# A four-layer mixture kernel: second experts' blocks ordered by row with weights streamed, sums kept in SBUF, third experts scattering finished rows

### What does this kernel compute?

```python
def _moe(x, ...):                                   # layer 2
    probs = jax.nn.softmax(xf @ w_gate + b_gate, axis=-1)
    top_p, top_i = jax.lax.top_k(probs, K)          # K = 2
    for e in range(E):                              # E = 8
        mask = active.any(axis=0)
        indices = jnp.where(mask, jnp.cumsum(mask) - 1, -1)
        h = jax.nn.gelu(sel @ w_fc[e] + b_fc[e], approximate=True)
        eo = h @ w_fcproj[e] + b_fcproj[e]
        out = out.at[indices].add(eo * rp)          # rows of out are shared by the experts
...
def _L3_xattn_ref(query, key, value, mask, ...):    # the last attention
    Q = query @ Wq.T + bq; K = key @ Wk.T + bk; V = value @ Wv.T + bv
    weights = jax.nn.softmax(jnp.where(m, Q @ K.T / sqrt(d_k), -inf), axis=-1)
    return weights @ V
...
def _L3_ffn_ref(x, Wr, W1, W2):                     # the third experts
    probs = jax.nn.softmax(t @ Wr, axis=-1)
    idx, pmax = jnp.argmax(probs, axis=-1), jnp.max(probs, axis=-1)
    kept = pos < cap
    h = jax.nn.relu(jnp.einsum('ecd,edf->ecf', ein, W1))
    eout = jnp.einsum('ecf,efd->ecd', h, W2)
    comb = jnp.where(kept[:, None], eout[flat], t)
    return comb * jnp.where(kept, pmax, 1)[:, None]
x = x + jnp.tanh(g_xattn[3]) * _L3_xattn_ref(_layernorm(x), ctx, ctx, mask, ...)
x = x + jnp.tanh(g_ffn[3]) * _L3_ffn_ref(_layernorm(x), ...)
```

### What was edited?

The planning phase, the phase that stored the sums and the last gather are no longer phases of their own. Blocks of the second experts go by row group, with the experts in turn inside each row group (blocks 0 to 7 are experts 0 to 7 of the first rows), and each expert's weights have semaphores of their own; the plan and the last attention's weight products are worked out inside this phase. The last attention reads `x` from the sums in SBUF, stores `x` plus the gated normalized row as the output of every token, and scatters rows of 514 values (normalized row, token number, factor, `x`) where there were 256. It also issues the loads of the third experts' first weights, and its engines have new orders. The third experts form the finished row from these values and scatter it straight to the output. The orders of the attention's steps and further lines of the same kind are cut.

```diff
+ROW3 = 2 * D + 2
...
-    sync.dma_start(scratch['moe_x3'][b * SPARE_ROWS:(b + 1) * SPARE_ROWS, :].rearrange("(p j) w -> p j w", j=2),
-                   k['zeros'][0:SPARE_ROWS // 2, 0:D].unsqueeze(1).broadcast_to([SPARE_ROWS // 2, 2, D])
+    sync.dma_start(scratch['moe_x3'][b * SPARE_ROWS:(b + 1) * SPARE_ROWS, :].rearrange("(p j) (h w) -> p (j h) w", j=2, h=2),
+                   k['zeros'][0:SPARE_ROWS // 2, 0:ROW3 // 2].unsqueeze(1).broadcast_to([SPARE_ROWS // 2, 4, ROW3 // 2])
...
-def phase_plan_two(nc, a, k, scratch, K2, prefetch):
...
+RING = 5
+EARLY_ROWS = 7
...
-def load_experts_two(nc, queue_a, queue_b, a, scratch, X):
-
-    for e in range(E):
-        queue_a.dma_start(X['w_fc'][:, e, :, :], a['L2_ffn_w_fc'][e].rearrange("(c p) n -> p c n", p=P)
-                          ).then_inc(X['fc_in'], 16)
-        queue_b.dma_start(X['w_out'][:, e, :, :], a['L2_ffn_w_fcproj'][e].rearrange("(c p) n -> p c n", p=P)
-                          ).then_inc(X['out_in'], 16)
...
+                for name, src in (('Wq3', 'L3_xattn_Wq'), ('Wk3', 'L3_xattn_Wk')):
+                    sync.dma_start(raw[name][:, :, :], a[src].rearrange("(c p) n -> p c n", p=P)
+                                   ).then_inc(m.sem('raw_in'), 16)
+                load_weights_of(0)
+                sync.wait_ge(m.sem('planned'), 3)
+                for group in (B // TOGETHER - 2, B // TOGETHER - 1):
+                    sync.wait_ge(*sent(k, group))
+                sync.wait_ge(m.sem('tail_zeroed'), 16 * E)
+                sync.wait_ge(k['zeroed'], 16 * (B + 1))
+                load_rows(0)
+                load_rows(1)
+                sync.dma_start(b_out[:, :, :], a['L2_ffn_b_fcproj'].partition_broadcast(P)).then_inc(m.sem('b_out_in'), 16)
+                sync.dma_start(acc[:, 0:EARLY_ROWS, :], base[:, 0:EARLY_ROWS, :]).then_inc(m.sem('acc_in0'), 16)
+                for e in range(1, E):
+                    load_weights_of(e)
+                    if e + 1 < RING:
+                        load_rows(e + 1)
+                sync.dma_start(acc[:, EARLY_ROWS:NJ, :], base[:, EARLY_ROWS:NJ, :]).then_inc(m.sem('acc_in1'), 16)
+                for j in range(RING, NBLK):
+                    load_rows(j)
...
+                pe.matmul(plan_ps[:, 0:E], k['ones'][0:T, 0:P], k['counted'][:, B // TOGETHER % 2, :], start=True,
+                          stop=True).then_inc(m.sem('counted'), 1)
+                pe.wait_ge(m.sem('raw_in'), 32)
+                for o in range(KD):
+                    for c in range(KD):
+                        mm = pe.matmul(wps[:, o * D:(o + 1) * D], raw['Wq3'][:, c, o * P:(o + 1) * P],
+                                       raw['Wk3'][:, c, :], start=(c == 0), stop=(c == KD - 1))
+                mm.then_inc(m.sem('products'), 1)
...
+                        pe.wait_ge(m.sem(f'out_in{j}'), 16)
+                        w = lambda f: w_out[:, j, f, :]
...
+                    done(v.tensor_tensor(filled[:, :].rearrange("p (r e) -> p r e", e=E),
+                                         count[:, :].unsqueeze(1).broadcast_to([P, NJ, E]),
+                                         iota[:, :].unsqueeze(2).broadcast_to([P, NJ, E]), ALU.is_gt))
+                    done(v.tensor_tensor_scan(upto[:, :], ones224[:, :], filled[:, :], 0.0, ALU.mult, ALU.add))
+                    done(v.tensor_scalar(filled[:, :], upto[:, :], place[:, 0:1], None, ALU.is_le))
+                    done(v.tensor_reduce(cell_of[:, :], filled[:, :], AX.X, ALU.add))
+                    v.tensor_scalar(upto[:, 0:NBLK], k['ident'][:, 0:NBLK], cell_of[:, 0:1], None, ALU.mult
+                                    ).then_inc(m.sem('cell_diagonal'), 1)
+                    v.wait_ge(m.sem('cells_spread'), 1)
+                    done(v.tensor_copy(cells[:, :], plan_ps[:, E:E + NBLK]))
+                    done(v.tensor_scalar(row_of[:, :], cells[:, :], 1.0 / E, -7.0 / 16.0, ALU.mult, ALU.add))
+                    done(v.tensor_scalar(row_of[:, :], row_of[:, :], MAGIC, None, ALU.add))
+                    done(v.tensor_scalar(row_of[:, :], row_of[:, :], -MAGIC, None, ALU.add))
+                    done(v.scalar_tensor_tensor(expert_of[:, :], row_of[:, :], -float(E), cells[:, :], ALU.mult, ALU.add))
+                    done(v.tensor_scalar(over[:, :], cells[:, :], CELLS - 0.5, float(E * PLACES // BLK), ALU.is_gt,
+                                         ALU.mult))
+                    done(v.scalar_tensor_tensor(block_of[:, :], expert_of[:, :], float(PLACES // BLK), row_of[:, :],
+                                                ALU.mult, ALU.add))
+                    v.tensor_tensor(block_i[:, :], block_of[0:1, :], over[0:1, :], ALU.max).then_inc(m.sem('planned'), 1)
...
-def phase_combine_two(nc, k, scratch, acc):
-    NJ = TOKENS // BLK
-
-    with ExitStack() as stack:
-        m = Machine(nc, stack, 'combine2')
-        parts, w = 4, NJ // 4
-        with nc.Block() as block:
-            @block.sync
-            def _(sync):
-                for j in range(parts):
-                    sync.dma_start(scratch['x3'][j * w * P:(j + 1) * w * P, :].rearrange("(j p) d -> p j d", p=P),
-                                   acc[:, j * w:(j + 1) * w, :]).then_inc(m.sem('x3_out'), 16)
-                sync.wait_ge(m.sem('x3_out'), 16 * parts)
...
+def x4_of(L, b):
+
+    return L['row'][:, b, D + 2:ROW3]
+
+
+def u4_of(L, b):
+
+    return L['row'][:, b, 0:D]
+
+
+def pieces_of(b):
+
+    p = b * T % BLK
+    first = BLK - p if BLK - p < T else T // 2
+    return ((0, first, p, b * T // BLK), (first, T, (p + first) % BLK, (b * T + first) // BLK))
...
-    sync.dma_start(L['x'][:, b, :], scratch['x3'][b * T:(b + 1) * T, :]).then_inc(h.sem(f'x_in{h.lane}'), 16)
+    for lo, hi, p, j in pieces_of(b):
+        sync.dma_start(x4_of(L, b)[lo:hi, :], L['acc'][p:p + hi - lo, j, :]).then_inc(h.sem(f'x_in{h.lane}'), 16)
     wait_past(sync, h, 'e3_attended', FOUR_DEPTH)
     sync.dma_start(L['ctx'][:, h.lane, :, :], a['ctx_1024'][b].rearrange("(c p) d -> p c d", p=SC)
                    ).then_inc(h.sem(f'ctx_in{h.lane}'), 16)
+    if b in (16, 18, 20, 22):
+        e = (b - 16) // 4
+        if b % 4 == 0:
+            load_w1(sync, a, L['experts'], e)
+        else:
+            load_w2(sync, a, L['experts'], e)
...
-    sync.wait_ge(*h.at('o3_normed'))
-    sync.dma_start(scratch['moe_y3'][E * CAP + b * T:E * CAP + (b + 1) * T, :], L['u'][:, b, :]
-                   ).then_inc(h.sem('u_out'), 16)
+    sync.wait_ge(*h.at('o3_final'))
+    sync.dma_start(L['out'][b], own(L, h, 'o3_final')).then_inc(h.sem(f'final_out{h.par}'), 16)
...
+    v.wait_ge(*h.at('o3_normed'))
+    if h.batch >= 2:
+        v.wait_ge(*h.paired('final_out', 2))
+    v.scalar_tensor_tensor(own(L, h, 'o3_final'), u4_of(L, h.batch), k['gate'][0:T, 7:8], x, ALU.mult, ALU.add
+                           ).then_inc(h.sem('o3_final'), 1)
...
+GROUPS = ((0, 8), (8, 16), (16, 24), (24, 28), (28, 30), (30, 31), (31, 32))
...
+                              L['row'][:, b, :], None).then_inc(k['pool_dma']['scattered1'], 16)
...
-        't3.0 t3.7 t3.2 t3.5 t3.6 t3.1 t3.4 t3.3 t3.8 t3.9 o3.0 t3.10 o3.1 o3.2 t3.11 t3.12 o3.3 o3.4 t3.13 '
...
+        't3.0 t3.1 t3.2 t3.3 t3.4 t3.5 t3.6 t3.7 t3.8 o3.0 t3.9 o3.1 t3.10 o3.2 t3.11 o3.3 t3.12 o3.4 t3.13 '
...
-        'q3.0 q3.1 q3.2 q3.3 q3.0 q3.1 q3.4 q3.5 q3.2 q3.6 q3.3 q3.7 q3.4 e3.0 q3.5 o3.0 q3.6 e3.1 q3.8 '
...
+        'q3.0 q3.1 q3.2 q3.0 q3.3 q3.1 q3.4 q3.5 q3.2 q3.6 q3.3 q3.7 e3.0 q3.4 q3.5 o3.0 q3.8 e3.1 q3.6 '
...
+            def _(gp):
+                for e in range(E):
+                    gp.wait_ge(m.sem('indexed'), e + 1)
+                    for t in range(TILES):
+                        gp.wait_ge(m.sem('y_copied'), e * TILES + t + 1)
+                        gp.indirect_dma_start(places, bass.IndirectOffsetOnAxis(ap=index[:, e % 2, t:t + 1], axis=0),
+                                              y[:, e % 2, t, :], None, bounds_check=TOKENS - 1, oob_is_err=False
+                                              ).then_inc(m.sem(f'y_out{e % 2}'), 16)
...
-                        v.tensor_copy(y[:, e % 2, t, :], o_ps[use % 2][0:T, 0:D]).then_inc(m.sem('y_copied'), 1)
...
-def phase_gather(nc, k, scratch, keep, out):
...
-                for b in range(B):
-                    sync.wait_ge(m.sem('final'), b + 1)
-                    sync.dma_start(out[b], x[:, b, :]).then_inc(m.sem('stored'), 16)
...
-                for b in range(B):
-                    v.wait_ge(m.sem(f'gathered{b}'), 16)
-                    v.scalar_tensor_tensor(x[:, b, :], y[:, b, :], factor[:, b:b + 1], x[:, b, :],
-                                           ALU.mult, ALU.add).then_inc(m.sem('final'), 1)
...
-                    gp.indirect_dma_start(y[:, b, :], None, scratch['moe_y3'],
-                                          bass.IndirectOffsetOnAxis(ap=index[:, b:b + 1], axis=0)
-                                          ).then_inc(m.sem(f'gathered{b}'), 16)
...
```

(82 more changed lines are left out.)

382 lines of the change are left out of this document (185 added, 197 removed), and 120 rows, old and new, of the table FOURTH_ORDER.

### What did one profiled run look like?

The page is one execution under the profiler, slowest core; times in us unless marked ns, Lnnn a source line. Parts: engine busy times, 40 slices in busy tenths (PEclk is TensorE's granted clock), DMA queues, the critical chain, the costliest instruction groups (busy, mean ns, idle before and its releaser), DMA issues. The chain is left out here.

```text
span 2604.7 us, 42278 instructions
## 1 busy us (share of the span) xinstructions
PE 2230.3 (86%) x14997; PEld 1874.3 (72%) x14997; DVE 1485.8 (57%) x3948; ACT 989.6 (38%) x2549; POOL 566.8 (22%) x986
## 2 busy tenths in 40 slices
PE   2889999999989999999973099999993999699992
PEld 2677777777878777777752099999993877577781
DVE  3368788888888888888853044444442455411102
ACT  0245465555455455645531033333331544211110
POOL 0122323242423433324221100000001343300004
PEclk9999999999999999999975599999996999899996
DMA  5000001010100101001001900000004222243314
GB/s 172 24 8 26 27 17 50 24 42 28 35 28 26 40 28 44 22 22 34 20 23 35 349 15 20 20 19 20 19 9 135 85 92 81 65 134 101 100 34 122
DMA packets 127950, 142.96 MB, mean 55 GB/s; under 512 B 22160, under 2 KB 117808, under 8 KB 127616
## 3 DMA queue, kind: packets, MB, share of 16 engines
q1 hardware_dynamic: 103520, 109.37, 13.6%
q0 software_dynamic: 6528, 15.84, 2.0%
q10 hardware_dynamic: 17696, 15.05, 1.9%
HBM read 100.40 MB, written 39.81 MB: 54 GB/s over the span
## 5 line engine op out<-in xcount | busy, mean ns | idle before, releaser
L1885 ACT ACTIVATE experts_moe_hiddenT<-experts_moe_h_ps,experts_moe_bias 128x128 f32<-128x128 f32 x504 | 143.7, 368 | 305.9 <-PE experts_moe_h_ps L1843 301.2
L1843 PEld LDWEIGHTS experts_moe_h_ps<-experts_moe_xT,experts_moe_w_now 128*128 128x128 f32 x2016 | 237.7, 194 | 7.4 <-DVE experts_moe_xT L1897 4.2
L1843 PE MATMUL experts_moe_h_ps<-experts_moe_xT,experts_moe_w_now 128*128 128x128 f32 x2016 | 238.3, 277 | 3.6 <-DVE experts_moe_xT L1897 3.6
L1855 PE MATMUL experts_moe_o_ps<-weights_w_out,experts_moe_hiddenT 128*128 x1008 | 227.8, 379 | 0.0
L1855 PEld LDWEIGHTS experts_moe_o_ps<-weights_w_out,experts_moe_hiddenT 128*128 128x128 f32 x1008 | 186.7, 190 | 22.8
L2550 PE MATMUL experts_o_ps<-experts_w,experts_hT 128*112 128x256 f32 x640 | 139.5, 379 | 0.0
L2568 ACT ACTIVATE experts_hT<-experts_h_ps 128x224 f32<-128x224 f32 (+1 forms) x128 | 51.7, 404 | 227.3 <-PE experts_h_ps L2538 227.3
L2550 PEld LDWEIGHTS experts_o_ps<-experts_w,experts_hT 128*112 128x112 f32 x640 | 112.7, 177 | 24.3
L2538 PE MATMUL experts_h_ps<-experts_xT,experts_w 128*128 128x224 f32 (+1 forms) x512 | 124.1, 404 | 0.0
L798 PE MATMUL one_ps_s<-one_s_keys,one_s_qT 128*112 128x448 f32 x256 | 122.8, 561 | 0.0
L2538 PEld LDWEIGHTS experts_h_ps<-experts_xT,experts_w 128*128 128x128 f32 x512 | 98.1, 192 | 25.2 <-issue 1.5
(11 more groups left out here) (427 smaller groups left out, 5365.4 us busy)
## 6 DMA issues: line engine op xcount, KB each, us to landing
experts_w<-in_L_ffn_W_dram SPq DMA_DIRECT2D x16, 1024.0 KB, 6.2
one_ctx<-in_ctx_dram ACTq DMA_DIRECT2D x32, 375.0 KB
four_ctx<-in_ctx_dram SPq DMA_DIRECT2D x32, 375.0 KB
weights_w_fc<-in_L_ffn_w_fc_dram SPq DMA_DIRECT2D x8, 1024.0 KB, 13.9
weights_w_out<-in_L_ffn_w_fcproj_dram SPq DMA_DIRECT2D x8, 1024.0 KB, 12.5
experts_moe_rows<-scratch_moe_x SPq DMA_DIRECT2D x63, 129.5 KB, 2.1
scratch_moe_x<-all_zeros SPq DMA_DIRECT2D x32, 140.0 KB
experts_rows<-scratch_moe_x SPq DMA_DIRECT2D x8, 560.0 KB, 8.8
```

The lines of the kernel that those rows point to most:

```text
L1843: mm = pe.matmul(h_ps[use % 4][:, f % 4 * P:(f % 4 + 1) * P], w_now[:, j % 2, c, f * P:(f + 1) * P], xT[:, j % 2, c * P:(c + 1) * P], star ...
L1855: mm = pe.matmul(o_ps[j % 2][:, 0:D], hT[:, j % 2, f * P:(f + 1) * P], w_out[:, bass.ds(e, 1), f, :].rearrange("p o n -> p (o n)"), start= ...
L1885: s.activation(hT[:, j % 2, f * P:(f + 1) * P], h_ps[use % 4][:, f % 4 * P:(f % 4 + 1) * P], ACT.Gelu_apprx_tanh, bias=bias[:, j % 2, f:f ...
```

### What were the times without the change?

| | PE | PEld | DVE | ACT | POOL |
|---|---|---|---|---|---|
| busy us in the span | 2230.3 | 1874.3 | 1485.8 | 989.6 | 566.8 |
| share | 86% | 72% | 57% | 38% | 22% |

### Faster or slower?

New time over old: 0.9693, so faster.

The changed kernel takes 2526.24 us, the median of 4 runs (2520.88 to 2535.67); the kernel before, with it on the same chip, takes 2602.81 us (2601.17 to 2613.68). The ratio is 0.9693, 95% interval 0.9664 to 0.9723: faster by 3.1%, about 77 us. (Ratios and intervals here come from the single runs and differ by up to 0.3% from the quotient of the two medians, 0.9706 for this pair.) That is the direction that was predicted, at 43 us above the predicted 2483 and 20 us above the top of the range.

A forecast was written before the change was run, and what follows sets the result against it. The prediction took TensorE to bound each phase and the gaps between phases to cost the rest; gains of 44 + 30 + 3 + 45 = 122 us gave 2480, taken as 2483 us, range 2462 to 2506.

The forecast's parts named there:

- The three gaps: Before the second experts' first matmul, before the last attention's first matmul, and at the kernel's end: gains of 49, 35, 45 us.
- Streaming weights: Second experts' blocks: weights keep ahead of the blocks; the stream's start and moved weight products cost about 5 us.
- 3 us allowance for the whole kernel: Whole kernel: 2483 us taken instead of 2480 for the doubled row traffic and VectorE's extra sum per batch.
- The attention was to fill 5 us more slowly: Last attention: 5 us taken from the 35 us gain before it, for a slower filling of the pipeline.
- the risk named as the strongest: Last attention's new fixed order: 3.8 us more per batch, through in-order waits, would eat all gain, giving about 2605 us.
- The last scatter: Between attention and third experts: one scatter instead of four of 1.25 us each, but more routing steps; gain 3 us.

### Why the change was faster, and why by less than predicted

**Main cause of the outcome.** The kernel got 3.1% faster (2602.8 to 2526.2 us) because TensorE lost three long waits between phases, 123.5 us in the profiles: the second experts' first matmul comes 21.0 us after their phase begins and not 67.6; the last attention's first matmul comes 15.3 us after the last block and not 48.1; and the kernel ends 6.8 us after the last expert result and not 50.8. The matrix work is the same, and the third experts take 276.1 us in both. The first of these was also tested by a run: with all weights waited for before the first block the same kernel takes 2558.5 us, ratio 0.9789 against 0.9693. The other two are read from the traces alone. Of the 123.5 us, 52.7 were given back elsewhere, for the most part because small loads that an engine waited for came late beside large transfers that had been added or moved: the largest single piece is TensorE's wait of 16.9 us for one load of 130 KB beside the stream of weights.

**The three gaps, predicted at 49, 35 and 45 us: right.** Measured 46.6, 32.8 and 44.1. The way of reading them was sound: find TensorE's last matmul of one phase and the first of the next, list which loads and steps must still happen between them after the change, and price them by the lines of the old trace. The small shortfall is loads: the first rows were issued 17.4 us after the phase began, since their issue waits until the zeroed tails have landed, and the attention needs three batches of `x` interleaved with context loads of 375 KB.

**Streaming weights was to cost about 5 us in the blocks: wrong, 24.1.** This is the largest miss. The prediction compared the rate of the weight stream (6 us per expert) with the pace of the blocks (7.3 us) and found that weights keep ahead. They did, except for block 1's expert: VectorE waited 7.4 us for its first weights and TensorE behind it 2.0. It did not ask what else used the same queue: the rows of block 5, 130 KB, are issued behind seven experts' weights and the sums, 19.7 us after their buffer is free, and land 14.7 us after that. TensorE idled 16.9 us for them, then ran at a lower granted clock (5.46 us for 16 matmuls, 3.62 at full clock). With those loads issued by GpSimd (1.7 us after the buffer is free, 6.0 us from issue to landing), the blocks took 464.6 us and not 484.5, and the ratio to the kernel before went from 0.9693 to 0.9630. The order by row is not to blame: without streaming the blocks took 462.1 us against 460.4 before.

**The first phase was not in the sum: wrong, 14.5 us longer.** The prediction put the doubled row traffic into a 3 us allowance for the whole kernel. The table's zeroing went from 140 to 281 KB per batch in a phase where the DMA engines are mostly idle, and that looked free. But SyncE issues it ahead of `x` and mask loads that engines wait for; VectorE's wait for `x` went from 6.0 to 13.8 us, GpSimd's for the mask from 65.5 to 81.6, and the last of the 32 batches came 17.7 us later (1221.8 against 1204.1). Doubling the zeroing in the old kernel alone delayed that batch by 16.2 us and made the kernel slower by 0.45% (interval 0.23 to 0.67). Moving the zeroing into the second experts made the changed kernel faster, ratio 0.9620, with the last batch at 1202.9. That it is the place in the queue, and not the shared DMA engines, is argued and not tested.

**The attention was to fill 5 us more slowly: wrong, 12.5 longer.** The early loads of the third experts' weights, which the prediction did not price, account for 10.3 of it: with them put back to the third experts' start, the attention took 247.9 us and not 258.2, and the third experts 275.9 where they took 276.1 (with the row loads and the zeroing moved as well, the attention took 250.9, so 7 to 10 us). Behind one of these loads VectorE waited 6.7 us for the attention's own `x`, and TensorE 5.0 for VectorE. They bought nothing, since the third experts' first matmul waits for scattered rows in any case. The cold start and the new order together are worth about 2 us net (the filling itself was slower, 262 matmuls in the first 50 us against 336, and the rest made up for it), so the risk named as the strongest, 3.8 us per batch from the new order, did not come.

**The last scatter was to gain 3 us: wrong, 1.6 longer.** From the attention's last context product to the last scatter's end it was 0.6 us shorter (16.6 against 17.3): the last group has one scatter and not four, but three rounds of routing steps end in this stretch where there was one. The first rows then took 2.0 us more from issue to the first matmul (6.7 against 4.6); their rows are twice as wide and the load is of 675 KB where it was 560, which is the likely cause.

**What holds it together.** With row loads, weight loads and zeroing all moved, the changed kernel takes 2486 us, ratio 0.9514. The prediction's 2483 was the time of a kernel whose loads never stand in each other's way. The match to 3 us is in part luck: the first phase, now without any zeroing, ends 4 us earlier than in the kernel before, which the prediction did not count on, and about 10 us of the losses in the blocks and the attention remain.

### What carries over to other kernels?

When a change starts work before its whole input has arrived, do not only compare the stream's rate with the pace of the work. Write down the issue order of each queue and find the smallest load that is needed while the stream runs: it is issued only after all that stands ahead of it in its engine's program, and then waits again for what is still in the queue, so it belongs earlier or on another engine's queue. The same goes for writes nobody waits for, and for prefetches that buy nothing: an average DMA share of 5 or 10% does not make them free, if the engine that issues them also issues loads that others wait for.

### What was not expected of the hardware?

A load of 130 KB issued by SyncE behind a stream that kept the DMA engines full (375 GB/s before it, 326 around it) landed 14.7 us after its issue (1504.8 to 1519.5), and loads of the same size from GpSimd beside the same stream (368 GB/s) landed after 6.0, without any wait of TensorE. The same zeroing cost next to nothing at 140 KB per batch (the last batch's mask at 1204.1 us against 1202.9 with none) and 15 to 18 us at 281. One idle stretch of 17 us also cost about 2 us after it, by the granted clock. Scattering finished rows straight to the output, with row numbers out of bounds for empty places, took GpSimd 0.94 us per 112 rows, the same as the in-bounds scatters of the kernel before.
